# Eight sets of gathered rows, gathers spread over the scatters, and indices read from their table, in the second edge stage of a two-layer graph network

## The edit

The number of sets rises from four to eight. POOL first issues the gathers of seven batches and then the rest between pairs of scatters, spread evenly, so that the last gather is issued four batches before the end: the lead goes from seven batches to four over the stage. POOL's part of the stage is written out for all 98 batches, where it was a loop of four batches with a written-out start and end. Gathers read their indices from the table `gather_idx`, and the copy to `g_idx` on VectorE is gone with its semaphore. The loops of the other engines go over eight batches in place of four.

```diff
-SETS = 4
+SETS = 8
...
+        FIRST_GATHERS_2 = 7
+        LAST_LEAD_2 = 4
...
-            def gather2(b, q, j):
+            def gather2(n):
+                b, j = n // J, n % J
+                q = b % SETS
+                if j == 0 and b >= SETS:
+                    pool.wait_ge(rT_psum, b - SETS + 1)
                 nc.gpsimd.indirect_dma_start(
                     hg[:, J * q + j, :], None, x1,
-                    bass.IndirectOffsetOnAxis(ap=g_idx[:, J * q + j:J * q + j + 1], axis=0)
+                    bass.IndirectOffsetOnAxis(ap=gather_idx[:, b, j:j + 1], axis=0)
                 ).then_inc(gathered2[q], 16)
 
-            def gather2_may_start(b):
-                now, before = counts(pool, b + 1, b - SETS + 1)
-                pool.wait_ge(const_pool, CONSTS)
-                pool.wait_ge(g2idx, now)
-                if is_past(b, SETS):
-                    pool.wait_ge(rT_psum, before)
-
-            def scatter2(b, u, j):
-                before, = counts(pool, 16 * (J * b + j))
-                pool.wait_ge(const_pool, CONSTS)
-                if (is_past(b, 1) or j > 1) and j % 2 == 0:
-                    pool.wait_ge(added2, before)
+            def scatter2(n):
+                b, j = n // J, n % J
+                if j == 0:
+                    pool.wait_ge(sidx2, b + 1)
+                    pool.wait_ge(sum2, b + 1)
+                if n > 0 and j % 2 == 0:
+                    pool.wait_ge(added2, 16 * n)
                 nc.gpsimd.indirect_dma_start(
-                    agg, bass.IndirectOffsetOnAxis(ap=r_idx[u][:, j:j + 1], axis=0),
-                    r_sum[u][:, j, :], None, compute_op=ALU.add).then_inc(added2, 16)
-
-            def body2(b, q):
-                u = q % 2
-                if exists(b + SETS):
-                    gather2_may_start(b + SETS)
-                    gather2(b + SETS, q, 0)
-                    gather2(b + SETS, q, 1)
-                pool.wait_ge(sum2, b + 1)
-                pool.wait_ge(sidx2, b + 1)
-                scatter2(b, u, 0)
-                scatter2(b, u, 1)
-                if exists(b + SETS):
-                    gather2(b + SETS, q, 2)
-                    gather2(b + SETS, q, 3)
-                scatter2(b, u, 2)
-                scatter2(b, u, 3)
+                    agg, bass.IndirectOffsetOnAxis(ap=r_idx[b % 2][:, j:j + 1], axis=0),
+                    r_sum[b % 2][:, j, :], None, compute_op=ALU.add).then_inc(added2, 16)
+
+
+            def gathered2_before(n):
+                first, last = FIRST_GATHERS_2 * J, J * (NB - LAST_LEAD_2) // 2
+                return min(NB * J, first + -(-(NB * J - first) * n // last))
 
             pool.wait_ge(sums_set, 16 * (NB + 1))
             pool.wait_ge(added, 16 * J * NB)
-            for b in range(SETS):
-                gather2_may_start(b)
-                for j in range(J):
-                    gather2(b, b % SETS, j)
-            for b in range(SETS):
-                body2(b, b)
-            with pool.Fori(SETS, NB - 9, SETS) as b:
-                for q in range(SETS):
-                    body2(b + q, q)
-            for b in range(NB - 6, NB):
-                body2(b, b % SETS)
+            for n in range(gathered2_before(0)):
+                gather2(n)
+            for n in range(NB * J // 2):
+                scatter2(2 * n)
+                scatter2(2 * n + 1)
+                for m in range(gathered2_before(n), gathered2_before(n + 1)):
+                    gather2(m)
...
-                if exists(b + SETS):
-                    gather2_rows(b + SETS, q)
...
-            for b in range(SETS):
-                gather2_rows(b, b)
```

More of the change, by code:

```diff
@@ L280, in build @@
         targets_normal = sem("targets_normal")
-        g2idx = sem("g2idx")
         gathered2 = [sem(f"gathered2_{u}") for u in range(SETS)]
@@ L872, in _ @@
                 body(i, i % AHEAD)
[L875 to L880, removed]
+            PER2 = 16 * J // SETS
             def row_moments(b, q, v):
-                arrived, biased = counts(dve, b * 16 + 64 - 16 * q, b - 1)
+                arrived, biased = counts(dve, b * PER2 + PER2 * (SETS - q), b - 1)
                 dve.wait_ge(const_pool, CONSTS)
@@ L1018, in _ @@
                     rel_body(b + q, q)
-            for b in range(NB - 6, NB + 1):
+            for b in range(NB - 2, NB + 1):
                 rel_body(b, b % SETS)
```

## The computation

```python
h = jnp.maximum(_layernorm(x, axis=-1), 0.0)
x = x + _L0_gnn_ref(h, edge_index_t, edge_type_3, ...)   # attention per edge, segment_sum over src
h = jnp.maximum(_layernorm(x, axis=-1), 0.0)
x = x + _L1_gnn_ref(h, L1_weight, L1_self_loop_weight, L1_bias, edge_index, edge_type_8, 50000)

def _L1_gnn_ref(x, weight, self_loop_weight, bias, edge_index, edge_type, num_entities):
    hr = jnp.einsum('nd,rdo->rno', x, weight)
    src, dst = (edge_index[0], edge_index[1])
    msg = hr[edge_type, src]
    agg = jax.ops.segment_sum(msg, dst, num_segments=num_entities)
    out = agg + x @ self_loop_weight + bias
    return jax.nn.relu(out)
```

## Where the time went without the edit

| | before |
|---|---|
| time, median of 3 runs | 3568.99 us (3565.54 to 3588.24) |
| the profiled execution, its own time | 3595.85 us |
| its span | 3593.9 us |
| PE busy | 79% of the span |
| DVE busy | 82% |
| ACT busy | 74% |
| POOL busy | 73% |
| 69 batches of the second edge stage, 2200 to 3100 us | 900 us |
| mean share of DMA engines busy, 2150 to 3000 us | 0.29 to 0.30 |

### Profiler output for the unedited kernel

One profiled execution on the slowest core, in us unless ns is written; L12 is line 12 of the kernel. 1 busy time (PEld: TensorE's weight loads), 2 busy tenths in 40 slices (PEclk: granted clock), 3 DMA queues, 4 the chain that ended last, 5 costly groups with the idle time before them and its releaser, 6 DMA issues. The chain is left out here.

```text
span 3593.9 us, 113657 instructions
## 1 busy us (share of the span) xinstructions
PE 2826.2 (79%) x41360; PEld 2037.3 (57%) x41360; DVE 2943.4 (82%) x8021; ACT 2675.6 (74%) x6427; POOL 2628.3 (73%) x2030
## 2 busy tenths in 40 slices
PE   0799888888888988888886477788787878775776
PEld 0677777676677777767775243344444434443665
DVE  3789888888888988888885488888888888886898
ACT  0788878878788888888885477777777777775776
POOL 6588888888878888888843578888888888886332
PEclk9999999999999999999997799999999999998888
DMA  8444444444444444444433222222232322222787
GB/s 276 137 87 86 85 80 83 84 79 82 82 81 83 86 83 86 85 82 86 83 63 56 71 41 39 40 40 39 40 41 40 40 40 40 40 40 43 251 291 260
DMA packets 356494, 311.72 MB, mean 87 GB/s; under 512 B 61724, under 2 KB 315441, under 8 KB 355736
## 3 DMA queue, kind: packets, MB, share of 16 engines
q0 software_dynamic: 150528, 128.58, 23.8%
q1 hardware_dynamic: 201774, 154.36, 14.8%
q10 hardware_dynamic: 4074, 27.62, 2.3%
HBM read 156.06 MB, written 128.47 MB: 79 GB/s over the span
## 5 line engine op out<-in xcount | busy, mean ns | idle before, releaser
L463 POOL DMA_INDIRECT hg<-in_x,g_idx x784 | 821.7, 1048 | 263.7 <-issue 245.2
L1514 PE MATMUL psum<-w_rel,hTs 128*128 128x512 f32 x784 | 411.4, 651 | 143.0 <-DVE own_sc L965 103.4
L1514 PE MATMUL psum<-w_rel,hTd 128*128 128x512 f32 x784 | 396.3, 629 | 119.2 <-DVE own_sc L965 85.8
L523 POOL DMA_INDIRECT hg<-x,g_idx x392 | 391.5, 999 | 130.0 <-issue 130.0
L481 POOL DMA_INDIRECT x<-summed,s_idx x196 | 335.5, 1712 | 115.2 <-issue 53.0
L481 POOL DMA_INDIRECT x<-summed_b,s_idx_b x196 | 335.0, 1709 | 114.0 <-issue 52.6
L1154 ACT COPY k_blk<-psum 32x1024 f32<-32x1024 f32 x392 | 393.3, 1003 | 30.6 <-PE psum L1348 22.5
L1141 ACT COPY a_blk<-a_turned 32x1024 f32<-32x1024 f32 x392 | 408.9, 1043 | 9.5
L540 POOL DMA_INDIRECT agg<-summed,s_idx x196 | 329.5, 1681 | 77.2 <-issue 57.6
L540 POOL DMA_INDIRECT agg<-summed_b,s_idx_b x196 | 322.5, 1646 | 70.2 <-issue 57.7
L1514 PEld LDWEIGHTS psum<-w_rel,hTs 128*128 128x128 f32 x784 | 140.2, 199 | 331.4 <-DVE own_sc L965 143.4
(11 more groups left out here) (206 smaller groups left out, 8184.9 us busy)
## 6 DMA issues: line engine op xcount, KB each, us to landing
m_dense<-m_strip SPq DMA_DIRECT2D x1568, 32.0 KB
agg<-b_self SPq DMA_DIRECT2D x98, 256.0 KB
x<-in_x ACTq DMA_DIRECT2D x10, 2500.0 KB, 45.7
hg<-in_x,g_idx POOLq DMA_INDIRECT x784
k_blk<-x SPq DMA_DIRECT2D x28, 448.0 KB, 3.7
a_blk<-x SPq DMA_DIRECT2D x28, 448.0 KB, 4.1
hg<-x,g_idx POOLq DMA_INDIRECT x392, 2.5
own_sc<-agg SPq DMA_DIRECT2D x14, 448.0 KB, 4.8
```

The source lines that it names most:

```text
L463: nc.gpsimd.indirect_dma_start(hg[:, 2 * J * v + s, :], None, x, bass.IndirectOffsetOnAxis(ap=g_idx[:, 2 * J * v + s:2 * J * v + s + 1], a ...
L523: nc.gpsimd.indirect_dma_start(hg[:, J * q + j, :], None, x1, bass.IndirectOffsetOnAxis(ap=g_idx[:, J * q + j:J * q + j + 1], axis=0)).the ...
L1514: last = nc.tensor.matmul(y[:, 512 * a:512 * (a + 1)], r_T[u][:, P * j:P * (j + 1)], w_rel[:, 4 * a:4 * (a + 1), :].rearrange("p r o -> p ...
```

## Expected

The prediction took POOL as the limit of the second edge stage, at 13.1 us a batch. Eleven gaps times 0.5 us saved 5.5 us, with the end unchanged: 3569 less 5.5 gave 3563.5 us, range 3548 to 3582 us.

## Measured

The edit cost 0.88% of the run time.

| | before | after |
|---|---|---|
| time, median | 3568.99 us (3560.5 to 3588.24, 5 runs) | 3603.48 us (3588.53 to 3610.18, 5 runs) |
| ratio to before, 95% interval | | 1.0088 (1.0052 to 1.0124) |
| the profiled execution, its span | 3593.9 us | 3593.9 us |
| second edge stage, first gather to end of the last scatter | 1318.3 us | 1334.0 us |
| first gather to first scatter | 39.33 us | 40.46 us |

The kernel became slower by about 0.9%, some 31 us. The two profiled executions happen to have equal spans, because the stages that the change does not touch took less time in the profiled execution of the kernel after (first gather at 1987.95 us against 1997.88 us, 272 us behind the stage against 277.7 us). The stage by itself is the thing to compare, and its three parts add up: +1.1, -21.7 and +36.2 us give +15.6 us.

A forecast was written before the change was run, and what follows sets the result against it.

The forecast's parts named there:

- the term for the stage's end: End of the second edge stage: unchanged, as the last four batches have no gathers in either kernel; no time added or saved.
- a longer lead of the gathers has nothing to hide: Steady part of the second edge stage: POOL's idle time is all issue time, none waits for data, so no gain.
- The limit of the steady part: Second edge stage: POOL is the limit, its gathers, scatters and time between instructions making 13.1 us a batch.
- the start: Before the first scatter: ten gathers, 13 us of POOL's work, move into idle waits of 8.50 and 8.83 us.
- the thinned gaps: Gaps between scatter pairs with one gather, not two: about 6.0 us, not 6.5; 11 gaps times 0.5 us, 5.5 us saved.
- The rival that was named: POOL's written-out loop and wide index table: 0.1 us more per gather, 39 us, about 3603 us; over 1% slower had chance 0.06.

## Review

### Why the prediction was wrong

The forecast was 3563.5 us, 5.5 us less than before; the kernel took 3603.5 us, 31 us more by the ratio, above the range of 3548 to 3582 us. A second comparison of the same two kernels gave 22 us more (15 to 29 us).

**The main cause.** Near the end of the stage the spread-out schedule lets the last gather of a batch slip behind the second pair of scatters of the batch four before. Then the gather, its landing, the moments on VectorE (mean and variance of the gathered rows), the sums and the scatters form a ring of 17.8 us a batch, where POOL alone needs about 12.9. It holds for batches 87 to 94 and costs 8 x 4.9 = 39 us. Issuing every gather one place earlier, with nothing else changed, removed it: the kernel took 3557 us, 0.57% less than the kernel before beside it (3577 us). One place later gave 16 late batches and 3644 us, against 3597 us for the changed kernel on the same chip. The kernel before with its gathers put behind the scatters, at the same lead of four batches, took 4157 us in its one run, 580 us more.

**The step that failed** is the term for the stage's end, put at nothing: "The end is unchanged, as the last four batches have no gathers in either kernel". It went with "a longer lead of the gathers has nothing to hide", which was read from POOL's waits alone; VectorE's waits for gathers were left out. Both count the lead in batches. The kernel before and the changed kernel both have a least lead of four, but the kernel before issues the last gather of a batch ahead of the second pair, and the changed kernel issues it behind that pair, 10.25 us after the first scatter of the batch four before, in place of 5.17 us. The profile before could have told that the room was small. VectorE's moments waited about 1.6 us a batch without a named releaser (148.5 us over 94 batches) and started 2.5 us after the issue of the batch's last gather, when it had landed. The ring from gather to moments to scatters to gather took, by an estimate from that trace, 12.6 us where no scatter is lengthened, just under the 12.86 us of POOL's own work, so only 0.3 of the 5.1 us could be hidden. The stretch from batch 86 on took 187.4 us and not 151.2 us.

**The limit of the steady part and the start were read rightly.** POOL's instructions and the 0.30 us between them set the pace of 86 batches before and after. Since the moving of ten gathers into the start takes work off POOL, a gain had to come, and it did. The first scatter started 40.5 us after the first gather, against 39.3 us before, with ten more gathers ahead of it.

**Its size was off.** For the thinned gaps 0.5 us each was forecast; in the trace a gap with one gather takes 5.78 us and one with two took 6.56 us before, so 0.78 us, and ten such gaps before batch 86 give about 8 us of the gain. A further part was not forecast at all: scatters became shorter, 13.4 us less over 86 batches, because fewer of them met a multiply of VectorE (the last section). The whole gain there is 21.7 us, four times the forecast. It was hidden by the 36 us at the end.

**The rival that was named** (each gather 0.1 us dearer from the wide table) forecast nearly the right time, about 3603 us, which was luck: the gathers took 999 ns against 1001 ns.

**Not settled.** The stage accounts for 15.6 us in the profiled pair. The rest of the 22 to 31 us is not seen in it. The profiled execution before was itself 27 us over its kernel's median; the first gather of the stage comes between 1972.5 and 1997.9 us in the profiled executions of six kernels with the same first stage. With the old schedule in the new code the kernel is 16 us slower than before (9 to 23 us), of which the stage shows 7 us (1325.4 against 1318.3 us). So writing out POOL's part with the table and eight sets may itself cost some microseconds, which no run shows for any of the three alone.

### What to carry to other kernels

Count the lead of a prefetch in instructions of the queue that issues it, not in iterations: ask for the last row of each batch which work of the same queue stands ahead of it, and whether that work waits for something the row feeds. A schedule that spreads a prefetch evenly should be checked at its thinnest place, by listing for each batch what its last gather stands behind; here one place was worth 1.2 to 1.5% of the kernel. An idle time that costs nothing today (1.6 us before the moments) can be one side of a ring that is nearly closed; add up the whole ring before spending it.

### What the runs showed of the hardware

The length of a scatter's issue depends on what VectorE is doing when it starts. From 2100 to 3100 us of the kernel before, 269 of 305 scatters took about 1.6 us and 36 took 2.0 to 2.1 us. All 36 started while VectorE's multiply `earlier` ran, which reads two tiles in SBUF for 0.67 us, and every scatter that started in it was long. Another 40 scatters overlapped with the same multiply but started before it, and none of these was long. Timeline of the kernel before, a short scatter and a long one with the multiply beside each:

```profile
2983.40 1.58 POOL L540 DMA_INDIRECT agg<-summed,s_idx  x1 [0.30 <-issue]
2983.41 0.71 DVE L933 TENSOR_TENSOR earlier<-same,lower 128x512 f32<-128x512 f32 x1
```

```profile
2592.01 0.68 DVE L933 TENSOR_TENSOR earlier<-same,lower 128x512 f32<-128x512 f32 x1
2592.07 2.08 POOL L540 DMA_INDIRECT agg<-summed,s_idx  x1 [0.30 <-issue]
```

The first scatter starts 0.01 us before the multiply and takes 1.58 us. The second starts 0.06 us after the multiply and takes 2.08 us. In this stage of all seven profiles 204 scatters started in the first 0.5 us of such a multiply, and 203 of them ended 1.43 to 1.49 us after the multiply's end, whenever they had started. So a scatter loses nearly what is left of the multiply, up to 0.55 us, and one that starts in its last 0.1 us loses nothing.

The changed kernel has 21 scatters over 1.75 us in the whole stage and the kernel before has 50. In the kernel before the moments start when a gather lands, so VectorE's phase is tied to POOL's order, and a scatter starts in the multiply again and again. With gathers that landed long ago this tie is gone for most of the stage: VectorE waited 15.1 us for gathers from 2200 to 3100 us, where it had waited 106.6 us. The schedule with a lead of four batches in the new code has the tie and 63 scatters over 1.75 us. The Trainium skill, page "SBUF — State Buffer", section "Who interferes with whom", states that a VectorE instruction with two SBUF inputs contends with a GpSimd instruction that reads SBUF. The trace agrees with that in which instructions meet, at up to 0.55 us a case. The same section says that an earlier probe did not show `tensor_tensor`, the kind of instruction that this multiply is, stalling a DMA, for a reason that it marks as inferred; the scatters measured here were held up by it, and the measurement decides. That the cause is a shared port is not shown by the runs, which show only when the two instructions hold each other up.

The second thing was how sharp the edge is. One gather, 1.3 us of POOL's work, moved by one place made the stage 38 us shorter one way (1334.0 to 1295.8 us) and 49 us longer the other (1330.6 to 1379.9 us), because a batch's pace is set by a ring and the cost comes back in every batch that the ring holds. The kernel changed by 42 to 52 us the first way, by the ratios to the kernel before, and by 47 us the second (3597.4 to 3644.5 us).
